# Storing half of the packed dot products from SP among the loads, and the rest from GpSimd later and in two transfers

## The edit

SP issues the stores of the eight 15-column windows of a group, four behind each of the first two loads of the group that follows, and waits for the copies of the stored group ahead of the first. GpSimd stores the eight 17-column windows, each as a transfer of column 0 and one of columns 1 to 16, and waits for more units ahead of each pair of windows: 5, 6, 7 and 8 units behind the group's end. The semaphore of a stored buffer is now two, one for each issuer. The loop of SP's loads is rewritten to hold the stores.

```diff
+LOADS_PER_GROUP = UNITS_PER_GROUP // UNITS_PER_LOAD
+SP_ORDER = [8, 12, 9, 13, 10, 14, 11, 15]
+POOL_ORDER = [0, 4, 1, 5, 2, 6, 3, 7]
+STORES_PER_LOAD = 4
+POOL_DMAS = 2 * len(POOL_ORDER)
+SP_STORED = 16 * len(SP_ORDER)
+POOL_STORED = 16 * POOL_DMAS
+POOL_AFTER = 5
...
+        def wait_stored(eng, buffer, groups):
+            eng.wait_ge(sp_stored[buffer], groups * SP_STORED)
+            eng.wait_ge(pool_stored[buffer], groups * POOL_STORED)
...
-                eng.wait_ge(stored[0], turn * HALF * 16)
+                wait_stored(eng, 0, turn)
                 copy_group(eng, copy, own, turn * GROUP_TURN + FIRST_UNITS, 0)
...
+            def store(first, tiles, buffer, k):
+                size = TWINS * WINDOWS[k] * tiles
+                to = out[bass.ds(first * TILE_SIZE + TWINS * sum(WINDOWS[:k]) * tiles, size)]
+                windows = packed[k:PARTITIONS:HALF, buffer, (2 * k + 1) * tiles:(2 * k + 1 + WINDOWS[k]) * tiles]
+                sp.dma_start(to.rearrange("(p c) -> p c", p=TWINS), windows).then_inc(sp_stored[buffer], 16)
+            def load_free(n, b, in_parts=False):
+                sp.wait_ge(dots_ready, (n - LOAD_RING + 1) * UNITS_PER_LOAD)
+                if in_parts:
+                    load_parts(b % LOAD_RING, n)
+                else:
+                    load(b % LOAD_RING, n)
+            def loads_and_stores(n, copied_units, first, tiles, buffer, last=False):
+                for b in range(LOADS_PER_GROUP):
+                    load_free(n + b, b, last and b == LOADS_PER_GROUP - 1)
+                    if b == 0:
+                        wait_copied(sp, copied_units)
+                    for k in SP_ORDER[b * STORES_PER_LOAD:(b + 1) * STORES_PER_LOAD]:
+                        store(first, tiles, buffer, k)
+            def group_turn(turn, last=False):
+                for buffer in range(PACKS):
+                    loads_and_stores(
+                        turn * (PACKS * LOADS_PER_GROUP) + buffer * LOADS_PER_GROUP,
+                        turn * GROUP_TURN - UNITS_PER_GROUP + FIRST_UNITS + buffer * UNITS_PER_GROUP,
+                        turn * (GROUP_TURN * TILES_PER_UNIT) - GROUP_TURN * TILES_PER_UNIT + FIRST_TILES + buffer * TILES_PER_GROUP,
+                        TILES_PER_GROUP, buffer, last and buffer == PACKS - 1)
             load_parts(0, 0)
             for b in range(1, LOAD_RING):
                 load(b, b)
-            with sp.Fori(1, TURNS - 1) as turn:
-                for b in range(LOAD_RING):
-                    sp.wait_ge(dots_ready, (turn - 1) * RING + (b + 1) * UNITS_PER_LOAD)
-                    load(b, turn * LOAD_RING + b)
             for b in range(LOAD_RING):
-                sp.wait_ge(dots_ready, (TURNS - 2) * RING + (b + 1) * UNITS_PER_LOAD)
-                if b < LOAD_RING - 1:
-                    load(b, LOADS - LOAD_RING + b)
-                else:
-                    load_parts(b, LOADS - 1)
+                load_free(LOAD_RING + b, b)
+            loads_and_stores(LOADS_PER_GROUP, FIRST_UNITS, 0, FIRST_TILES, 1)
+            with sp.Fori(1, GROUP_TURNS) as turn:
+                group_turn(turn)
+            group_turn(GROUP_TURNS, True)
+            wait_copied(sp, UNITS - WHOLE_UNITS)
+            for k in SP_ORDER:
+                store((UNITS - WHOLE_UNITS - UNITS_PER_GROUP) * TILES_PER_UNIT, TILES_PER_GROUP, 0, k)
             for n in range(WHOLE_UNITS):
                 wait_copied(sp, UNITS - WHOLE_UNITS + n + 1)
                 sp.dma_start(whole_out[n], whole[:, n, :, :]).then_inc(whole_stored[n], 16)
...
-        ORDER = [k for m in range(4) for k in (m, m + 4, m + 12, m + 8)]
         @block.gpsimd
         def _(pool):
-            def store_rows(first, tiles, buffer):
-                for k in ORDER:
-                    size = TWINS * WINDOWS[k] * tiles
-                    to = out[bass.ds(first * TILE_SIZE + TWINS * sum(WINDOWS[:k]) * tiles, size)]
-                    windows = packed[k:PARTITIONS:HALF, buffer, (2 * k + 1) * tiles:(2 * k + 1 + WINDOWS[k]) * tiles]
-                    pool.dma_start(to.rearrange("(p c) -> p c", p=TWINS), windows).then_inc(stored[buffer], 16)
-            wait_copied(pool, FIRST_UNITS)
-            store_rows(0, FIRST_TILES, 1)
+            def store_columns(first, tiles, buffer, k, columns):
+                size = TWINS * WINDOWS[k] * tiles
+                to = out[bass.ds(first * TILE_SIZE + TWINS * sum(WINDOWS[:k]) * tiles, size)]
+                part = slice(columns.start * tiles, columns.stop * tiles)
+                window = slice((2 * k + 1 + columns.start) * tiles, (2 * k + 1 + columns.stop) * tiles)
+                pool.dma_start(to.rearrange("(p c) -> p c", p=TWINS)[:, part],
+                               packed[k:PARTITIONS:HALF, buffer, window]).then_inc(pool_stored[buffer], 16)
+            def store_rows(first, tiles, buffer, units):
+                for n, k in enumerate(POOL_ORDER):
+                    if n % 2 == 0:
+                        wait_copied(pool, units + POOL_AFTER + n // 2)
+                    store_columns(first, tiles, buffer, k, slice(0, 1))
+                    store_columns(first, tiles, buffer, k, slice(1, WINDOWS[k]))
+            store_rows(0, FIRST_TILES, 1, FIRST_UNITS)
             with pool.Fori(0, GROUP_TURNS) as turn:
                 for buffer in range(PACKS):
-                    wait_copied(pool, turn * GROUP_TURN + FIRST_UNITS + (buffer + 1) * UNITS_PER_GROUP)
                     store_rows(turn * (GROUP_TURN * TILES_PER_UNIT) + FIRST_TILES + buffer * TILES_PER_GROUP,
-                               TILES_PER_GROUP, buffer)
-            wait_copied(pool, UNITS - WHOLE_UNITS)
-            store_rows((UNITS - WHOLE_UNITS - UNITS_PER_GROUP) * TILES_PER_UNIT, TILES_PER_GROUP, 0)
-            pool.wait_ge(stored[0], (GROUP_TURNS + 1) * HALF * 16)
-            pool.wait_ge(stored[1], (GROUP_TURNS + 1) * HALF * 16)
+                               TILES_PER_GROUP, buffer,
+                               turn * GROUP_TURN + FIRST_UNITS + (buffer + 1) * UNITS_PER_GROUP)
+            store_rows((UNITS - WHOLE_UNITS - UNITS_PER_GROUP) * TILES_PER_UNIT, TILES_PER_GROUP, 0, UNITS - WHOLE_UNITS)
```

More of the change, by code:

```diff
@@ L75, in pairwise_dots_kernel @@
         copied = [sem("dve_copied"), sem("act_copied")]
-        stored = [sem(f"stored{b}") for b in range(PACKS)]
+        sp_stored = [sem(f"sp_stored{b}") for b in range(PACKS)]
+        pool_stored = [sem(f"pool_stored{b}") for b in range(PACKS)]
         whole_stored = [sem(f"whole_stored{n}") for n in range(WHOLE_UNITS)]
@@ L129, in copy_all @@
             copy_group(eng, copy, own, FIRST_UNITS, 0)
-            eng.wait_ge(stored[1], HALF * 16)
+            wait_stored(eng, 1, 1)
             copy_group(eng, copy, own, FIRST_UNITS + UNITS_PER_GROUP, 1)
             with eng.Fori(1, GROUP_TURNS) as turn:
-                eng.wait_ge(stored[0], turn * HALF * 16)
+                wait_stored(eng, 0, turn)
                 copy_group(eng, copy, own, turn * GROUP_TURN + FIRST_UNITS, 0)
-                eng.wait_ge(stored[1], turn * HALF * 16 + HALF * 16)
+                wait_stored(eng, 1, turn + 1)
                 copy_group(eng, copy, own, turn * GROUP_TURN + FIRST_UNITS + UNITS_PER_GROUP, 1)
-            eng.wait_ge(stored[0], GROUP_TURNS * HALF * 16)
+            wait_stored(eng, 0, GROUP_TURNS)
             copy_group(eng, copy, own, UNITS - WHOLE_UNITS - UNITS_PER_GROUP, 0)
@@ L183, in _ @@
                 sp.dma_start(whole_out[n], whole[:, n, :, :]).then_inc(whole_stored[n], 16)
+            wait_stored(sp, 1, GROUP_TURNS + 1)
+            wait_stored(sp, 0, GROUP_TURNS + 1)
             for n in range(WHOLE_UNITS):
                 sp.wait_ge(whole_stored[n], 16)
-        ORDER = [k for m in range(4) for k in (m, m + 4, m + 12, m + 8)]
         @block.gpsimd
         def _(pool):
-            def store_rows(first, tiles, buffer):
-                for k in ORDER:
-                    size = TWINS * WINDOWS[k] * tiles
-                    to = out[bass.ds(first * TILE_SIZE + TWINS * sum(WINDOWS[:k]) * tiles, size)]
-                    windows = packed[k:PARTITIONS:HALF, buffer, (2 * k + 1) * tiles:(2 * k + 1 + WINDOWS[k]) * tiles]
-                    pool.dma_start(to.rearrange("(p c) -> p c", p=TWINS), windows).then_inc(stored[buffer], 16)
-            wait_copied(pool, FIRST_UNITS)
-            store_rows(0, FIRST_TILES, 1)
+            def store_columns(first, tiles, buffer, k, columns):
[5 more added lines that the diff above has]
+                               packed[k:PARTITIONS:HALF, buffer, window]).then_inc(pool_stored[buffer], 16)
```

## The program it belongs to

```python
def _L0_rec_ref(x):                      # x: (16384, 32, 128) float32
    B, N, D = x.shape
    dot = jnp.einsum('bnd,bmd->bnm', x, x)
    iu, ju = jnp.triu_indices(N, k=1)
    return dot[:, iu, ju]
```

## Where the time went without the edit

| what | before |
|---|---|
| time, median of 3 runs | 725.76 us (725.53 to 725.80) |
| the profiled execution: time, span | 725.82 us, 724.1 us |
| TensorE matmuls busy | 535.1 us (74%) |
| VectorE busy | 497.4 us (69%) |
| ScalarE busy | 416.9 us (58%) |
| GpSimd busy | 137.9 us (19%) |
| chain that ended last: loads of x | 77% of the span |
| moved by DMA | 303.19 MB, mean 419 GB/s |

### Profiler output for the unedited kernel

One profiled execution on the slowest core, in us unless ns is written; L12 is line 12 of the kernel. 1 busy time (PEld: TensorE's weight loads), 2 busy tenths in 40 slices (PEclk: granted clock), 3 DMA queues, 4 the chain that ended last, 5 costly groups with the idle time before them and its releaser, 6 DMA issues.

```text
span 724.1 us, 37250 instructions
## 1 busy us (share of the span) xinstructions
PE 535.1 (74%) x16384; PEld 521.4 (72%) x16384; DVE 497.4 (69%) x1008; ACT 416.9 (58%) x1009; POOL 137.9 (19%) x260
## 2 busy tenths in 40 slices
PE   5777777786777876777787676876758777687784
PEld 4777676786766876777777676876758767687774
DVE  3778678586676766768667586776866667676674
ACT  3656556465565655556556475565655556565563
POOL 0220404004040130401304022040220402204012
PEclk9999999999999999989999999999999999999999
DMA  9999999999999999999999999999999999999996
GB/s 369 422 425 429 432 425 427 427 429 427 427 428 426 430 429 426 429 427 429 428 427 429 428 428 429 416 411 429 433 426 403 413 431 432 424 403 422 424 415 232
DMA packets 28075, 303.19 MB, mean 419 GB/s; under 512 B 8352, under 2 KB 8352, under 8 KB 9440
## 3 DMA queue, kind: packets, MB, share of 16 engines
q1 hardware_dynamic: 19872, 270.54, 88.3%
q0 software_dynamic: 8192, 32.53, 11.2%
HBM read 268.44 MB, written 34.60 MB: 418 GB/s over the span
## 4 chain that ended last, share of the span: by engine, by line
DMA 77%; PE 18%; issue 2%; DVE 2%; SPq 1%; DVEq 0%
DMA x<-x_t 77%; PE gram L97 18%; DVE packed L112 1%; DVE packed L114 1%; SPq L159 0%; SPq L165 0%; DVEq L59 0%; DVE whole L112 0%; SPq L166 0%
## 5 line engine op out<-in xcount | busy, mean ns | idle before, releaser
L97 PE MATMUL gram<-x 128*64 128x64 f32 x16384 | 535.1, 229 | 183.8 <-DMA x<-x_t 154.1
L97 PEld LDWEIGHTS gram<-x 128*64 128x64 f32 x16384 | 521.4, 145 | 197.4 <-DVE packed L114 150.2
L112 DVE COPY packed<-gram 32x512 f32<-32x512 f32 x496 | 337.9, 681 | 213.0 <-PE gram L97 205.9
L112 ACT COPY packed<-gram 32x512 f32<-32x512 f32 x496 | 286.1, 577 | 290.4 <-PE gram L97 287.5
L197 POOL DMA_DIRECT2D dots<-packed x256 | 137.7, 538 | 572.8 <-DVE packed L114 524.8
L114 DVE COPY packed<-gram 32x224 f32<-32x224 f32 x496 | 184.0, 371 | 0.0
L114 ACT COPY packed<-gram 32x224 f32<-32x224 f32 x496 | 165.4, 333 | 0.0
L112 DVE COPY whole<-gram 32x512 f32<-32x512 f32 x16 | 10.9, 681 | 10.0 <-PE gram L97 9.8
L112 ACT COPY whole<-gram 32x512 f32<-32x512 f32 x16 | 9.2, 577 | 11.9 <-PE gram L97 11.8
L112 ACT ACT_TABLE_LOAD x1 | 1.3, 1283 | 0.9 <-PEq L218 0.9
L218 POOL MEMSET const-float32-0.0<- 128x1 f32 x1 | 0.1, 93 | 0.4 <-issue 0.4
## 6 DMA issues: line engine op xcount, KB each, us to landing
x<-x_t SPq DMA_DIRECT2D x126, 2048.0 KB, 17.7
dots<-packed POOLq DMA_DIRECT2D x120, 136.0 KB, 10.2
dots<-packed POOLq DMA_DIRECT2D x120, 120.0 KB, 11.7
x<-x_t SPq DMA_DIRECT2D x4, 1024.0 KB, 11.2
whole_dots<-whole SPq DMA_DIRECT2D x8, 256.0 KB, 10.9
dots<-packed POOLq DMA_DIRECT2D x8, 68.0 KB, 10.6
dots<-packed POOLq DMA_DIRECT2D x8, 60.0 KB, 12.0
```

The lines of the kernel that those rows point to most:

```text
L97: last = nc.tensor.matmul(own, x[:, b, cols], x[:, b, cols], start=True, stop=True)
L112: done = copy(to[:, 0:HALF, :, :], dots)
```

## On the chip

New time over old: 1.0062, so slower.

| what | measured |
|---|---|
| time after the change, median of 4 runs | 729.87 us (729.34 to 730.70) |
| time before, beside it | 725.64 us (724.60 to 725.80) |
| ratio | 1.0062, 95% interval 1.0050 to 1.0074 |
| the profiled execution's span | 728.3 us (724.1 before) |

The change costs 0.6%, about 4.2 us.

A forecast was written before the change was run, and what follows sets the result against it. The kernel was taken as bound by its DMA engines, with TensorE mostly waiting for loads. The terms -2 + 2.1 - 4.9 + 3 = -1.8 us gave a forecast of 724.0 us, range 717 to 734.

The forecast's parts named there:

- The middle: In the long middle of the run, almost no change was expected: about 2 us saved against 2.1 us given back.
- 2 us saved on SP's cheaper queue: 15.25 MB move from GpSimd's queue at 39.9 engine-us per MB to SP's at 37.8, saving about 2 us.
- 2.1 us for 128 more transfers: The 256 stores of before carry 4.2 us of excess, so 128 more transfers cost an estimated 2.1 us.
- the copies would not wait for buffers: Buffers released 5 to 8 units later leave 8 units of 2.8 us against a 10.2 us landing, so no waits.
- the last load would land up to 4.9 us sooner: At the end, up to 2.1 MB of stores no longer run beside the last loads; at 428 GB/s, up to 4.9 us.
- GpSimd's late last pair would give about 3 us back: At the end, GpSimd's last pair of stores waits for the last copy, and its landing costs about 3 us.
- The strongest way to slower: SP's eight-row transfers spread over all engines, 16-column ones stay on one half, carrying about 5% over the mean: about 760 us.

## Afterwards

### Why the prediction was wrong

The forecast was 724.0 us, a little faster; 729.87 us was measured. The main cause is the wait added for the last group. There GpSimd's stores are held back by 5 to 8 units, and behind that group there are only 8 units left to hide them. GpSimd starts its sixteen stores at 714.80 us, 1.1 us before TensorE has done its last product, and issues them until 723.4 us. With that wait alone taken back the kernel took 725.66 us, as before the change. With that wait alone added to the kernel before, it took 730.63 us.

- **The middle was forecast as neutral: right in its sum.** The forecast set 2 us saved on SP's cheaper queue against 2.1 us for 128 more transfers. With the new way of storing in every group but the last, the kernel took 725.92 us, 1.0006 times the kernel before (0.9996 to 1.0016). The two terms themselves were one figure used twice, once by bytes and once by transfers: what GpSimd's queue costs above SP's price. By the queue shares that was 4.3 us before and 4.3 us after, with 256 transfers of GpSimd in both, so neither the saving nor its return is seen. The Trainium skill, "DMA: Bandwidth & Descriptors", section "Issuing engines are not separate DMA queues", says that transfers from SP, ScalarE and GpSimd run on the same sixteen DMA engines, so that another issuer saves only issuing time. The trace agrees: from 0 to 640 us the mean rate is 424 GB/s in both kernels.
- **That the copies would not wait for buffers: right.** In the list of waits of the changed kernel VectorE and ScalarE wait for TensorE (205.5 and 286.7 us in `packed`'s copies, as before) and never for a store.
- **That the last load would land up to 4.9 us sooner: right in kind, too large.** It landed 3.7 us sooner (712.93 against 716.60 us). The computation ended 3.0 us sooner (715.9 against 718.9 us), as TensorE's last four units are then one piece of 7.68 us, in which it no longer waits for loads. Either half of the move is enough: with SP's stores behind the last loads and GpSimd's undelayed the computation ended at 716.1 us, and with GpSimd's delay alone added to the kernel before, at 715.0 us. But it was no gain of time: with the last group stored by GpSimd alone, undelayed, the computation ended at 720.1 us, and the kernel took 725.92 us against 725.66. The likeliest reason lies in the DMA itself. The last store of a run raises its semaphore sixteen times, and in the packed traces the sixteenth increment came at 723.65 us before the change, and at 723.72 and 723.85 us in these two runs, wherever the computation ended. In all three, the sixteenth increments of the last stores follow each other at 0.6 to 0.7 us without a gap. So one share in sixteen of the DMA's work lags behind the rest and is busy to the end. (With the last group stored by GpSimd alone, the other fifteen shares were done only at 723.58 us, so there the late computation would have ended the kernel at nearly the same time.)
- **That GpSimd's late last pair would give about 3 us back: this step failed.** It counted the landing of one pair alone, as if the other windows trickled out while the last units are computed. The landing was of that size: the last store landed at 726.73 us, 3.3 us after its issue was done. Left out were the issues in series ahead of it. In the trace all sixteen stand in one block of 8.59 us from 714.80 us on, 7.5 us of it after TensorE's end, and 1.6 us to close the program follow the landing. From the end of TensorE's work to the end of the span it was 724.1 - 718.9 = 5.2 us before and 728.3 - 715.9 = 12.4 us after. So 7.2 us were given back in place of 3, and 7.2 - 3.0 = 4.2 us is the measured loss. How that parts between the number of issues and their late start is not shown. With the eight windows in one transfer each, still late, the kernel took 728.21 us, 1.7 us less; but it then ended on the lagging share of the DMA, on which that edit put other bytes. While the stores were held back, the DMA stood at 0.58 of its time from 704 to 716 us, with the data lying ready.
- **The strongest way to slower was named as uneven halves of the DMA engines, at about 760 us: it did not come.** The 128 stores from SP added 21920 - 19872 = 2048 packets, 16 each: the 8 rows and 8 more. The Trainium skill, same page, section "Why a DMA increments its semaphore by 16 and not by 1", gives a transfer of SP the largest number of engines up to 16 that divides its rows, the lowest-numbered ones, each with one increment; GpSimd's take turns. By that rule 8 rows use 8 engines, and the trace agrees in the count: 8 + 8 packets. The middle kept its 424 GB/s, so nothing there ran 5% slower. Which engines they were no run here shows. The true way to slower, stores held back past the end of the work, was in the forecast as a term of its sum and was not priced as a danger.

What stays open: GpSimd starts 3.0 to 3.1 us after the copy it waits for in the last group (711.72 to 714.80 us after the change, 699.48 to 702.50 before), but 0.7 us after one in the loop (308.37 to 309.03 us). Before the change these 3 us were hidden; after it they stand on the path that ends last, so they are part of the loss. (The chain above counts from a later copy, at 713.60 us; by the program the copy at 711.72 us is the one.) What the 3 us are was not tried. Nor is it shown why one share of the DMA's work lags.

### What to carry to other kernels

A delay that is harmless in a loop has to be priced again in the last turn, where the work that was to hide it runs out: count the units left behind the last group, and read when its first and last issue would stand. Where the DMA is the limit, ask of each wait at the end whether the DMA has other bytes to move meanwhile; here it stood at 0.58 of its time with data lying ready. Transfers that one engine issues in series must be added up (16 x 0.54 = 8.6 us), and not taken by the landing of the last one. A mean share of the DMA hides how unevenly its work lies: compare the last of a transfer's sixteen increments with the one before it.

### What the runs showed of the hardware that was not expected

One share in sixteen of the DMA's work fell behind the others all through the run: in the kernel before, the last increment of a load came 0.1 us after the fifteenth at 6 us and 8.3 us after it at 626 us, and the last load was complete for fifteen shares at 707.14 us and for the sixteenth at 716.60 us.

Halving the issues of GpSimd at the end took 4.9 us off their last issue but only 1.7 us off the time. The stores of GpSimd and of SP then met in the DMA (share 0.95 from 716 to 720 us), SP's stores of whole units took 13.1 us to land instead of 11.0, and the last of them was complete for fifteen shares at 722.63 us and for the sixteenth at 725.68 us.

GpSimd's closing DRAIN is part of the end when GpSimd works last. With the wait added to the kernel before, it stood for 2.69 us behind the landing of the last store (725.87 to 728.56 us); in the changed kernel it was over 1.4 us after that landing.
